# Attention over edges with its gates: the gate chain placed over the turn of the iteration, and fewer VectorE instructions for maxima, carries and keep factors

### What is the reference?

```python
h = gat_conv(h, src, dst, W1, al1, ar1)            # two of these (second: W2, al2, ar2, residual)
    feat = (h @ W).reshape(N, H, D)                # H = 4 heads, D = 64
    el, er = sum(feat * al, -1), sum(feat * ar, -1)
    e = leaky_relu(el[src] + er[dst], 0.2)
    ex = exp(e - segment_max(e, dst)[dst])
    rst = segment_sum(feat[src] * (ex / segment_sum(ex, dst)[dst]), dst)
    return elu(rst)
gate = sigmoid(silu(rbf @ V1 + b1) @ V2 + b2)      # rbf: 64 attributes of each edge
aggr = segment_sum(gate * h[src], dst)             # the message layer
```

### What was edited?

The first steps of the gate chain stand later in the iteration (TensorE's transposes behind visit 4 and not 0, VectorE's copy behind 5 and not 1, the first product behind 8 and not 3, Silu behind the last weighing), the second product behind visits 13 and 15, and Tanh behind visits 2 and 3 of the next iteration; the gates are stored an iteration later, a row block further on in DRAM, and TensorE fills PSUM once with the bias ahead of the loop for the Tanh of the first iteration. The indices are loaded at once when their buffer is free, ahead of the other tables. `joint` (0 or -BIG) stands in the tables in the place of `goes_on` (1 or 0), and a table `taken` is added. With it the masking of `shrink` goes into the exponent, and `keep` is built by three small matmuls that add up in PSUM (1 + hot*taken + hot*shrink), and copied out. Both maxima's ends are multiplied in one instruction, the carry lives in `around`, and the first add of an iteration is a multiply of the whole row by `keep` and then the add that the other visits have. The diff, cut to its core (declarations and the message layer's offset of one block left out):

```diff
...
+            dve.tensor_scalar(taken[:, :, :], same0[:, :].unsqueeze(2).broadcast_to([P, NC, H]), -1.0, None, ALU.mult)
+            dve.tensor_scalar(joint[:, :], same0[:, :], -1.0, BIG, ALU.add, ALU.mult)
...
+            def sources(i, p):
+                sp.dma_start(index[:, p, :], M.src_col[:, bass.ds(i * U, U)]).then_inc(index_up[p], 16)
...
-                sp.wait_ge(shrunk_up, i + 1)
+                sources(i + 2, p)
+                sp.wait_ge(keep_in, i + 1)
...
-                sp.wait_ge(gates_up, 2 * i + 4)
-                sp.dma_start(M.gates[layer - 1][bass.ds(i * P, P), :], gate[:, p, :, :].rearrange("p v f -> p (v f)"))\
-                    .then_inc(gate_stored[p], 16)
+                sp.wait_ge(gates_up, 2 * i + 2)
+                sp.dma_start(M.gates[layer - 1][bass.ds(i * P, P), :], gate[:, 1 - p, :, :].rearrange("p v f -> p (v f)"))\
+                    .then_inc(gate_stored[1 - p], 16)
...
-                hold(pe, shrunk_up, i + 1, passed_pe)
-                pe.matmul(keep_p, K.ones[:, :], shrink[:, :], start=True, stop=True).then_inc(keep_in, 1)
...
                         sums(i, p, u)
-                        if u == 0:
+                        if u == 4:
                             gate_turn(i, p, j)
-                        if u == 3:
+                        if u == 8:
                             gate_first(i)
-                        if u in (8, 10):
-                            gate_second(i, (u - 8) // 2)
                         if u in after:
                             next(steps, None)
+                        if u in (13, 15):
+                            gate_second(i, (u - 13) // 2)
...
+                act.activation(shrink[:, :], old[:, 2, :], ACT.Exp).then_inc(shrink_up, 1)
...
             def tanh(i, p, j, c):
+
                 if c == 0:
-                    act.wait_ge(gate_stored[p], j * 16 + 16)
+                    act.wait_ge(gate_stored[1 - p], j * 16 + 16)
                 act.wait_ge(gate_in, 2 * i + c + 1)
-                act.activation(gate[:, p, 2 * c:2 * c + 2, :].rearrange("p v f -> p (v f)"), psH[:, c, :], ACT.Tanh, scale=0.5)\
+                act.activation(gate[:, 1 - p, 2 * c:2 * c + 2, :].rearrange("p v f -> p (v f)"), psH[:, c, :], ACT.Tanh, scale=0.5)\
                     .then_inc(gates_up, 1)
...
-                        if u == 6:
+                        if u in (2, 3):
+                            tanh(i, p, j, u - 2)
+                        if u == OWN - 1:
                             silus(i)
-                        if u >= OWN - 2:
-                            tanh(i, p, j, u - (OWN - 2))
-                        if u == OWN - 1:
                             weights(i + 1, 1 - p)
+            for c in range(2):
+                tanh(NI, 0, NI // 2, c)
...
-                link.run(dve.tensor_scalar(through[:, 0, :], goes_on[:, p, 1:U + 1], -1.0, BIG, ALU.add, ALU.mult))
-                dve.tensor_tensor(through[:, 1, :], through[:, 0, :], alike[:, p, :], ALU.add)
+                dve.tensor_tensor(through[:, :], joint[:, p, 1:U + 1], alike[:, p, :], ALU.add)
...
-                dve.tensor_scalar(ends[:, 0, :], K.visit_of[:, :], run[:, P - 1:P], None, ALU.mult)
-                dve.tensor_scalar(ends[:, 1, :], K.visit_of[:, :], top[:, 0:1], None, ALU.mult).then_inc(ends_up, 1)
+                dve.tensor_tensor(ends[:, :, :], K.visit_of[:, :].unsqueeze(1).broadcast_to([R, 2, U]),
+                                  maxima[:, P - 1:P + 1].unsqueeze(2).broadcast_to([R, 2, U]), ALU.mult).then_inc(ends_up, 1)
...
-                link.run(dve.tensor_copy(last[:, :], carry[:, U:U + 1]))
-                dve.tensor_copy(carry[:, 0:1], last[:, :])
-                dve.tensor_tensor_scan(carry[:, 1:U + 1], whole[:, p, :], ends_p[:, 0:U], last[:, 0:1], ALU.add, ALU.max)
-                link.run(dve.tensor_tensor_scan(back[:, U - 1::-1], through[:, 1, ::-1], ends_p[:, 2 * U - 1:U - 1:-1], -BIG, ALU.add, ALU.max))
-                dve.tensor_copy(around[:, 0, :], carry[:, 0:U])
-                dve.tensor_tensor(around[:, 1, :], through[:, 0, :], back[:, 1:U + 1], ALU.add).then_inc(around_up, 1)
+                last = around[:, 1 - p, 0, U:U + 1]
+                dve.tensor_copy(around[:, p, 0, 0:1], last)
+                dve.tensor_tensor_scan(around[:, p, 0, 1:U + 1], whole[:, p, :], ends_p[:, 0:U], last, ALU.add, ALU.max)
+                link.run(dve.tensor_tensor_scan(back[:, U - 1::-1], through[:, ::-1], ends_p[:, 2 * U - 1:U - 1:-1], -BIG, ALU.add, ALU.max))
+                dve.tensor_tensor(around[:, p, 1, 0:U], joint[:, p, 1:U + 1], back[:, 1:U + 1], ALU.add).then_inc(around_up, 1)
...
-                dve.tensor_scalar(old[:, 2, :], old[:, 2, :], 0.0, None, ALU.min)
+                dve.tensor_scalar(old[:, 2, :], old[:, 2, :], 0.0, joint[0:1, p, 0:1], ALU.min, ALU.add)
...
-                dve.wait_ge(shrink_up, i + 1)
-                dve.tensor_copy(shrink[:, H:2 * H], goes_on[0:1, p, 0:1].broadcast_to([1, H]))
-                dve.tensor_scalar(shrink[:, 0:H], shrink[:, 0:H], goes_on[0:1, p, 0:1], None, ALU.mult).then_inc(shrunk_up, 1)
-                yield
-
-                link.run(dve.tensor_copy(first_n[:, :], hotT[:, 0, 0:1]))
                 dve.wait_ge(keep_in, i + 1)
-                dve.tensor_scalar(other[:, :], keep_p[:, H:2 * H], first_n[:, 0:1], -1.0, ALU.mult, ALU.mult)
-                link.run(dve.tensor_scalar(same[:, :], keep_p[:, 0:H], first_n[:, 0:1], None, ALU.mult))
-                dve.scalar_tensor_tensor(keep[:, p, :], other[:, :], 1.0, same[:, :], ALU.add, ALU.add).then_inc(keep_up, 1)
+                dve.tensor_copy(keep[:, p, :], keep_p).then_inc(keep_up, 1)
...
-                    for h in range(H):
-                        s = acc[:, bass.ds(t * ROW + h * HW, HW)]
-                        ins = dve.scalar_tensor_tensor(s, s, keep[:, p, h:h + 1], psP[:, u % BANKS, h * HW:h * HW + HW],
-                                                       ALU.mult, ALU.add)
-                else:
-                    s = acc[:, bass.ds(t * ROW, ROW)]
-                    ins = dve.tensor_tensor(s, s, psP[:, u % BANKS, 0:ROW], ALU.add)
-                ins.then_inc(added, 1)
+                    kept = acc[:, bass.ds(t * ROW, ROW)].rearrange("q (h d) -> q h d", d=HW)
+                    dve.tensor_tensor(kept, kept, keep[:, p, :].unsqueeze(2).broadcast_to([P, H, HW]), ALU.mult).then_inc(scaled, 1)
+                    dve.wait_ge(scaled, i + 1)
+                s = acc[:, bass.ds(t * ROW, ROW)]
+                dve.tensor_tensor(s, s, psP[:, u % BANKS, 0:ROW], ALU.add).then_inc(added, 1)
...
-                        if u == 1:
+                        if u == 5:
                             gate_copy(i)
...
```

More of the change, by code:

```diff
@@ L434, in visit_tables @@
         alike = sb("alike", [P, NC])
+        taken = sb("taken", [P, NC, H])
+        joint = sb("joint", [P, NC])
         local_t = sb("local_t", [P, V])
@@ L475, in _ @@
             sp.dma_start(by_visit(M.whole), whole[:, :].unsqueeze(2), allow_slow_non_contiguous=True).then_inc(stored, 16)
-            sp.dma_start(by_visit(M.goes_on), same0[:, :].unsqueeze(2), allow_slow_non_contiguous=True).then_inc(stored, 16)
-            sp.wait_ge(stored, 32 + (8 + H) * 16)
+            sp.dma_start(by_visit(M.joint), joint[:, :].unsqueeze(2), allow_slow_non_contiguous=True).then_inc(stored, 16)
+            sp.dma_start(M.taken.rearrange("(c p) h -> p c h", p=P), taken[:, :, :]).then_inc(stored, 16)
+            sp.wait_ge(stored, 32 + (9 + H) * 16)
         @block.tensor
@@ L1011, in attend @@
     NI = S.NI
-    TABLES = 6
+    TABLES = 7
     with ExitStack() as ctx:
@@ L1023, in attend @@
         alike = sb("alike", [H, 2, U])
-        goes_on = sb("goes_on", [H, 2, U + 1])
+        joint = sb("joint", [H, 2, U + 1])
+        taken = sb("taken", [1, 2, H])
         lists = sb("lists", [2, S.V], I32)
@@ L1027, in attend @@
         er = sb("er", [P, R])
-        run = sb("run", [R, P])
-        top = sb("top", [R, P])
+        maxima = sb("maxima", [R, 2 * P])
+        run, top = maxima[:, 0:P], maxima[:, P:2 * P]
         ends = sb("ends", [R, 2, U])
-        last = sb("last", [H, 1])
-        carry = sb("carry", [H, U + 1])
         back = sb("back", [H, U + 1])
-        around = sb("around", [H, 2, U])
-        through = sb("through", [H, 2, U])
+        around = sb("around", [H, 2, 2, U + 1])
+        through = sb("through", [H, U])
         spread = sb("spread", [R, 2, U])
@@ L1043, in attend @@
         old = sb("old", [1, 3, H])
[L1044 to L1047, removed]
+        shrink = sb("shrink", [1, H])
         keep = sb("keep", [P, 2, H])
@@ L1053, in attend @@
         er_p = psE[:, 0:3 * R].rearrange("p (u k h) -> p u h k", k=3, h=H)
-        top_p, old_p, keep_p = psE[:, 3 * R:4 * R], psE[0:1, 4 * R:5 * R], psE[:, 5 * R:5 * R + 2 * H]
+        top_p, old_p, keep_p = psE[:, 3 * R:4 * R], psE[0:1, 4 * R:5 * R], psE[:, 5 * R:5 * R + H]
```

(53 more changed lines are left out.)

### Where does the old version spend its time?

How to read it: one execution, slowest core, us unless ns; L and a number is a source line. 1 busy time by engine, 2 the same in 40 slices (tenths; PEclk the granted TensorE clock), 3 DMA queues, 4 the chain that set the end, 5 groups by cost and what they waited for, 6 DMA issues and landing times. The chain is left out here.

```text
span 8245.6 us, 163743 instructions
## 1 busy us (share of the span) xinstructions
PE 6258.0 (76%) x31396; PEld 4445.5 (54%) x31397; DVE 5844.3 (71%) x16890; ACT 4573.5 (55%) x14214; POOL 5376.0 (65%) x5301
## 2 busy tenths in 40 slices
PE   0578888888888758888888888506888888888879
PEld 0445555555555545555555555305666666666668
DVE  4577777777777767777777777786666666666633
ACT  0467777777777547777777787652222222222222
POOL 1277777777777467777777777517777777777721
PEclk9888888888888879889898888758999999999989
DMA  3555655555655545555555555565555555555533
GB/s 63 160 154 174 177 173 172 172 170 173 175 170 159 153 141 154 153 152 155 155 153 154 152 158 150 162 192 157 161 155 161 156 158 156 162 157 158 157 116 108
DMA packets 814276, 1285.12 MB, mean 156 GB/s; under 512 B 458724, under 2 KB 548632, under 8 KB 812634
## 3 DMA queue, kind: packets, MB, share of 16 engines
q0 software_dynamic: 266736, 753.44, 33.4%
q1 hardware_dynamic: 547402, 531.03, 20.0%
q10 hardware_dynamic: 80, 0.02, 0.0%
HBM read 1088.41 MB, written 248.31 MB: 162 GB/s over the span
## 5 line engine op out<-in xcount | busy, mean ns | idle before, releaser
L1197 POOL DMA_INDIRECT attend_G<-table,attend_index x3392 | 3486.5, 1028 | 1276.2 <-issue 838.2
L1246 PE MATMUL attend_psP<-attend_G,attend_hot 128*128 128x260 f32 x6656 | 2334.0, 458 | 219.8 <-DVE attend_hot L1355 111.9
L1336 ACT ACTIVATE attend_G<-attend_G 128x64 f32<-128x64 f32 x9984 | 2447.9, 339 | 6.8
L1742 POOL DMA_INDIRECT messages_G<-h,messages_index x1696 | 1735.0, 1023 | 572.4 <-issue 438.4
L1246 PEld LDWEIGHTS attend_psP<-attend_G,attend_hot 128*128 128x128 f32 x6656 | 1230.3, 214 | 742.9 <-DVE all_acc L1449 305.1
L1449 DVE TENSOR_TENSOR all_acc<-all_acc,attend_psP 128x260 f32 x3120 | 1307.0, 419 | 249.6 <-PE attend_psP L1246 133.6
L1796 PE MATMUL messages_psP<-messages_G,messages_hot 128*128 128x256 f32 x3328 | 881.4, 394 | 97.9 <-DVE all_acc L1895 96.8
L1274 PE MATMUL attend_psH<-attend_V,attend_hidden 128*128 128x256 f32 x3328 | 865.5, 390 | 0.0
L1833 ACT ACTIVATE messages_gate<-messages_psG 128x512 f32<-128x512 f32 x416 | 248.4, 597 | 1090.3 <-PE messages_psG L1788 1090.3
L1788 PE MATMUL messages_psG<-messages_W,messages_hidden 128*128 128x256 f32 x3328 | 846.1, 384 | 0.0
L1895 DVE TENSOR_TENSOR all_acc<-all_acc,messages_psP 128x256 f32 x1664 | 694.8, 418 | 205.7 <-DVE messages_G L1877 85.7
(11 more groups left out here) (254 smaller groups left out, 8107.2 us busy)
## 6 DMA issues: line engine op xcount, KB each, us to landing
attend_local_b<-local_row SPq DMA_DIRECT2D x212, 512.0 KB
gates<-attend_gate SPq DMA_DIRECT2D x212, 512.0 KB
messages_early<-gates SPq DMA_DIRECT2D x212, 512.0 KB
attend_G<-table,attend_index POOLq DMA_INDIRECT x3392
attr<-in_edge_attr_dram SPq DMA_DIRECT2D x96, 512.0 KB, 6.1
attend_rbf<-attr SPq DMA_DIRECT2D x848, 32.0 KB
messages_G<-h,messages_index POOLq DMA_INDIRECT x1696
messages_rbf<-attr SPq DMA_DIRECT2D x848, 32.0 KB
```

The source lines that it names most:

```text
L1197: pool.indirect_dma_start(G[:, p, u, :], None, M.table, bass.IndirectOffsetOnAxis(index[:, p, u:u + 1], 0))\
L1246: pe.matmul(psP[:, u % BANKS, 0:ROW], hot[:, p, u, :], G[:, p, u, :], start=True, stop=True).then_inc(summed, 1)
L1336: ins = act.activation(row, row, ACT.Copy, scale=G[:, p, u, h * HW + D:h * HW + HW])
L1742: pool.indirect_dma_start(G[:, p, u, :], None, M.h3, bass.IndirectOffsetOnAxis(index[:, p, u:u + 1], 0))\
```

### How long did it take before?

| | |
|---|---|
| time, median of 3 runs | 8252.56 us (8251.9 to 8252.85) |
| the profiled execution's own time | 8247.37 us |
| its span | 8245.6 us |
| PE busy | 6258.0 us (76%) |
| DVE busy | 5844.3 us (71%) |
| ACT busy | 4573.5 us (55%) |
| POOL busy | 5376.0 us (65%) |
| stretch 600 to 2800 us (first attention layer) | PE 1780.88, DVE 1674.30, ACT 1675.32, POOL 1573.88 us busy of 2200 |
| granted TensorE clock there | 0.88 of full speed |
| stretch 6300 to 7900 us (message layer) | PE 1319.73, DVE 1062.89, ACT 398.87, POOL 1193.12 us busy of 1600 |

### Did it help?

The kernel now needs 4.2% more time.

The changed kernel takes 8593.43 us (median; 8585.84 to 8595.5), the kernel before 8252.23 us in the same runs: ratio 1.0418, 95% interval 1.0404 to 1.0432. The span of the profiled execution went from 8245.6 to 8593.5 us.

What follows compares the result with a forecast made beforehand. GpSimd's gathers were taken to pace the 208 attention iterations at 21.3 us each; of 1.2 us of stalls per iteration 0.8 would come back: 208 x 0.8 = 166 us, 8252.6 - 166 = 8086, stated as 8080 us, range 7990 to 8190.

Steps and rivals of the forecast that it cites:

- off GpSimd's path: Attention iterations: the 5 to 6 us freed per iteration lie outside GpSimd's own work, so only stalls come back.
- the stalls: GpSimd's idle before gathers beyond 0.30 us each: about 258 us, 1.2 us per iteration, from sums freeing gather buffers late.
- GpSimd's pace, 21.3 us per iteration: Attention iterations: 16 gathers of 1.03 us with 0.30 us between them make a floor of 21.3 us.
- 166 us: Attention layers: forecast gain, 0.8 of 1.2 us of stalls won back in each of 208 iterations.
- several adds of distance: Gate chain put over the turn of the iteration: each wait gets this slack, removing up to 5.0 us ScalarE idle.
- the 5.0 us per iteration: ScalarE in the attention iterations: idle that the gate chain's move was to remove, at most this much.
- The VectorE savings: VectorE loses ten small instructions of 0.14 to 0.21 us or a little more, some 2 us per iteration, against one small copy.
- The rival for slower: ScalarE: Tanh behind Exp takes a third 1.28 us table load, then waits 3.7 us; about 8350 us; slower had chance 0.07.

### Why was the prediction wrong?

**The main cause.** The change takes a step out of VectorE's list of steps for the next iteration, but leaves the list of places. So the step in which VectorE waits for the keep factors slid from the place behind its add of visit 14 into the one behind its add of visit 12. TensorE makes these factors behind its sum of visit 15, and the change puts half of the second gate product, about 2.1 us, ahead of its sums of visits 14 and 15. VectorE therefore waits 2.9 us per iteration (602.1 us in all; in the kernel before it did not wait there), and the adds behind it, with the first ones of the next iteration, come late. TensorE is left light at the turn of the iteration (busy for 0.95 and 1.07 of 2 us in two stretches in a row), its clock falls to half and stays there for some 10 us of each 23.9 us. With the one step put back behind add 14, and all else of the change kept, the kernel took 8117.13 us and not 8593.43; with the gate chain's move alone and VectorE's last two steps moved forward by hand (the shrink scaling from behind add 12 to behind 11, the keep step from behind 14 to behind 12), it took 8537.2 us and not 8159.55. The slide costs 5.9% in the one kernel and 4.6% in the other.

**Which step failed.** The prediction said that all the change removes is off GpSimd's path, so that the freed time can only give the stalls back. That is the step that failed: it counted what the instructions cost and not what they held in place, and took every step that remained to stay where it was. VectorE's new wait for the keep factors, 2.9 us per iteration, stands in no term of its sum, and neither does TensorE's clock. Nor was the wait off GpSimd's path: GpSimd's waits for sums went from 133.5 to 258.2 us in 1900 us of the first layer, and an iteration from 22.6 to 23.9 us. The diff shows the slide. A `yield` goes with the shrink scaling, and VectorE's set of places isn't in the diff at all, which means that it has eight entries for seven steps.

**GpSimd's pace, 21.3 us per iteration.** The prediction took 16 gathers of 1.03 us with 0.30 us between them as what paces an iteration. As a floor no run contradicts it. With the step put back the period was 21.4 us, and GpSimd's busy and idle time for the gathers fell from 3486.5 + 1276.2 = 4762.7 us to 3470.8 + 1153.1 = 4623.9 us, by 139 us, where 166 us was forecast; the kernel's time fell to 0.9821 of before, inside the range of the prediction. In the changed kernel this pace doesn't bind: the gathers wait for sums, and the period is 23.9 us.

**The gate chain's move.** The prediction gave each wait of the chain several adds of distance. That was right in direction: alone the move gave 8159.55 us, 1.3% less than before. In 1900 us of the first layer ScalarE's wait for the second product fell from 340.0 to 85.0 us. But the 5.0 us per iteration that ScalarE was to be freed of mostly moved: its wait for the first product rose from 80.8 to 242.2 us, and a wait of 204.0 us for the argument of its Exp came up. With the keep step put back ScalarE still waited 176.6 and 187.2 us for these two and 21.6 us for the second product, 4.4 us per iteration against 5.0 before, and the kernel was faster than before all the same. So what sped it up was not ScalarE's idle time as such; which of the chain's waits held the gathers was not tried one by one.

**The VectorE savings.** They were forecast at some 2 us per iteration and came to 242 us in 208 iterations, 1.2 us. The durations of what was removed, less those of what was added, do come to some 1.9 us, but VectorE's short instructions overlap (one of 0.15 us at 4013.57 is followed by the next at 4013.65), and busy time counts the overlap once. With the gate chain at its old places the savings did not shorten the kernel but made it 0.7% slower, with a wait for keep of 0.99 us; the slide is in that kernel too, and whether this wait is the whole cause was not tried. With the gate chain moved and the keep step behind add 14 they go, with the earlier index loads, with a small gain: 0.9821 against 0.9871 of before.

**The clock.** The prediction had no term for it. The granted clock in the first attention layer went from 0.88 to 0.79, a share of half-rate time of 0.24 and 0.42. That is 0.42 x 23.9 - 0.24 x 22.6 = 4.6 us more of it per iteration (22.6 us is the first layer's period before, 2200 us over 1557 gathers times 16), and as an estimate work that takes 4.6 us at half rate takes 2.3 us at the full one. That is the right size and no more: the period grew by 1.3 us in this layer and by 2.0 us in the other. That the clock carries most of the loss, and isn't only a companion, is shown by 18 matmuls without use put into TensorE's idle time at the turn: VectorE still waited 2.3 us, TensorE had more work, its clock rose to 0.92, and the kernel took 8264.6 us, 329 us less, where putting the keep step back gave 476 us. The clock is not all there is to it: the same 18 matmuls ahead of the keep matmuls raised it to 0.89 too, VectorE's wait grew to 3.8 us, and the kernel stayed at 8587.57 us.

The Trainium skill describes such a case in "TensorE: Matmul & The Clock Gate", section "HAM oscillation — how this bites in real kernels": a loop in which TensorE waits in every turn has its clock lowered in every turn, and the matmuls behind the wait run at half rate. By that section the trace agrees in kind, with one stretch at 0.50 per iteration. The section's waits are for transfers and longer than those of the changed kernel, where at 800 to 2700 us TensorE's longest is 1.1 us ahead of a matmul and 1.5 us ahead of a weight load.

**The rival for slower.** The prediction saw a slower kernel as possible if Tanh behind Exp took a third table load of 1.28 us and then waited 3.7 us for its product, with ScalarE at over 22 us per iteration and 8350 us in all. The third load did not come: ScalarE still has two per iteration, 84 and 84 in 84 iterations, of 1283 ns. Tanh's wait for its product was 85.0 us in 80 iterations, 1.1 us, and not 3.7. Nor does the 8350 us follow from the sum, as its 22.0 us lies between what an iteration of the kernel before took in the two layers (22.6 and 21.8 us). It was nearer to the result than the forecast by luck.

### What carries over to other kernels?

Where steps are dealt out to places by a counter or a generator, taking one out moves all that follow: check for every wait that remains what it waits for, and whether its producer has moved the other way in the same change. Two edits that are each cheap or even good (0.7% slower and 1.3% faster here) can meet in one wait, so time them apart and together. A wait of an engine with slack isn't free if it leaves TensorE light: most of the cost here was not the wait but the half-rate work behind it, so look at the granted clock by stretches of an iteration and not only at the busy shares.

### What did the runs show that was not expected?

- In the changed kernel both layers have the same period, 23.88 us (2200 us over 1474 gathers, times 16) and 23.86 us (1500 us over 1006), though before they differed (22.6 and 21.8 us). Each iteration has the same stretch at the half clock: the mean clock is 0.78 or 0.79 in each of 40 stretches of 24 us in the first layer. Before the change, and with the keep step put back, it lies between 0.78 and 0.93 in such stretches, and from 1024 to 1048 us the kernel before had the full clock throughout: there some iterations have a long stretch, others a short one or none. Whether the clock holds the period of 23.9 us was not settled.
- The half-rate stretch is much longer than the light stretch ahead of it. In the changed kernel TensorE is light for 4 us and then at half rate for about 10 us, all of them counted as busy in full. In the kernel before it was idle longer in one piece and at half rate for only some 3.4 us, as its windows of 2 us show:

```profile
4004.00:4006.00 2.00, 0.00 (x0) 0.00 (x0) 1.86 (x8) 1.98 (x9) 1.45 (x2) 1.00 0.69 234
4006.00:4008.00 2.00, 1.87 (x9) 1.12 (x10) 2.00 (x6) 1.31 (x2) 1.63 (x2) 0.64 0.55 129
4008.00:4010.00 2.00, 2.00 (x6) 1.45 (x7) 0.97 (x2) 2.00 (x7) 1.69 (x2) 0.50 0.48 133
4010.00:4012.00 2.00, 1.93 (x24) 1.27 (x23) 1.73 (x7) 2.00 (x10) 1.40 (x2) 1.00 0.34 83
...
```

  The length is not a property of the kernel alone: in the next iteration of the kernel before it was some 6.8 us, and with the keep step put back one iteration had 10.0 us and the next 3.4 us. What decides between them was not settled.
- The 18 added matmuls raised the clock nearly as much behind visits 12 and 14 (0.89), where TensorE was at the full clock anyway, as in the gaps (0.92).
